# Causal attention with a sparse expert layer: keys split in the first head's stack, and the last half pair's W_O product made per job and token by token

**Profiler page.** One profiled execution on the slowest core, in us unless ns is written; L12 is line 12 of the kernel. 1 busy time (PEld: TensorE's weight loads), 2 busy tenths in 40 slices (PEclk: granted clock), 3 DMA queues, 4 the chain that ended last, 5 costly groups with the idle time before them and its releaser, 6 DMA issues.

```text
span 730.9 us, 15008 instructions
## 1 busy us (share of the span) xinstructions
PE 697.1 (95%) x4849; PEld 603.2 (83%) x4849; DVE 628.2 (86%) x1392; ACT 565.7 (77%) x1311; POOL 490.0 (67%) x496
## 2 busy tenths in 40 slices
PE   7879999899999999999999999999999999999984
PEld 6669999778888888888888888888887888888773
DVE  8967777689999999999999999989898989999882
ACT  5925555478888888898889888888888888888861
POOL 5464444166878786868786868695868585868661
PEclk9889999999999999999999999999999999999997
DMA  7614722153536261707080807161616161625001
GB/s 226 172 47 115 169 59 53 40 116 70 126 66 137 50 147 45 165 20 178 15 178 14 183 21 161 36 160 36 146 44 152 36 146 37 149 52 130 5 20 43
DMA packets 53947, 68.76 MB, mean 94 GB/s; under 512 B 7312, under 2 KB 28144, under 8 KB 53872
## 3 DMA queue, kind: packets, MB, share of 16 engines
q1 hardware_dynamic: 51568, 63.09, 37.3%
q0 software_dynamic: 2304, 4.72, 2.7%
HBM read 12.73 MB, written 4.72 MB: 24 GB/s over the span
## 4 chain that ended last, share of the span: by engine, by line
PE 80%; DVE 9%; DMA 4%; POOL 3%; issue 2%; ACT 1%; SPq 1%; ACTq 0%
PE ps_big L1236 18%; PE ps_mid L1270 16%; PE ps_z L1289 7%; PE ps_z L1290 6%; DMA k_st<-k_parts 4%; PE ps_misc L1101 3%; PE ps_misc L1103 3%; PE ps_misc L1102 3%; PE ps_big L1190 2%; PE ps_big L1289 2%; PE ps_big L1290 2%; PE ps_big L1233 2%; PE ps_z L1215 2%; PE ps_z L1214 2%; PE ps_misc L1119 2%; DVE neg_max L998 2%
## 5 line engine op out<-in xcount | busy, mean ns | idle before, releaser
L609 POOL TENSOR_TENSOR probs<-probs,rden 128x1024 f32<-128x1024 f32 (+7 forms) x256 | 290.9, 1149 | 131.3 <-DVE rden L1033 130.3
L998 DVE TENSOR_REDUCE neg_max<-ps_big 128x1 f32<-128x1024 f32 (+7 forms) x256 | 192.5, 752 | 34.8 <-PE ps_big L1236 31.1
L779 ACT ACTIVATE pT_hi<-ps_mid 128x512 fp32r<-128x512 f32 (+3 forms) x384 | 181.7, 491 | 50.9 <-PE ps_mid L1270 46.7
L1236 PE MATMUL ps_big<-k_st,q_st 128*128 128x512 f32 (+2 forms) x768 | 207.9, 380 | 6.2 <-DMA k_st<-k_parts 3.3
L1044 DVE TENSOR_TENSOR pT_lo<-ps_mid,pT_hi 128x512 fp32r<-128x512 f32 (+3 forms) x384 | 203.6, 545 | 7.8 <-ACT pT_hi L779 6.8
L766 ACT ACTIVATE probs<-ps_big,neg_max 128x1024 f32<-128x1024 f32 (+7 forms) x256 | 190.2, 743 | 16.8 <-DVE neg_max L998 14.2
L1270 PE MATMUL ps_mid<-ident,probs 128*128 128x128 f32 x1152 | 175.0, 274 | 4.7 <-DVE pT_lo L1044 3.4
L1270 PEld LDWEIGHTS ps_mid<-ident,probs 128*128 128x128 f32 x1152 | 137.1, 141 | 27.6 <-issue 8.6
L1236 PEld LDWEIGHTS ps_big<-k_st,q_st 128*128 128x128 f32 x768 | 119.6, 194 | 10.9 <-DMA k_st<-k_parts 4.1
L1289 PE MATMUL ps_z<-pT_hi,v_st 128*128 128x256 f32 x448 | 118.6, 297 | 0.4 <-DVE pT_lo L1044 0.4
L1290 PE MATMUL ps_z<-pT_lo,v_st 128*128 128x256 f32 x448 | 111.7, 281 | 0.0
(11 more groups left out here) (210 smaller groups left out, 1269.6 us busy)
## 6 DMA issues: line engine op xcount, KB each, us to landing
k_st<-k_parts SPq DMA_DIRECT2D x128, 256.0 KB
q_st<-q_parts SPq DMA_DIRECT2D x128, 128.0 KB
y_dram<-y_sb SPq DMA_DIRECT2D x40, 64.0 KB
raw_gu<-in_L_ffn_Wg_dram SPq DMA_DIRECT2D x9, 176.0 KB, 3.2
raw_gu<-in_L_ffn_Wu_dram SPq DMA_DIRECT2D x9, 176.0 KB, 3.3
raw_d<-in_L_ffn_Wd_dram SPq DMA_DIRECT2D x9, 128.0 KB, 3.2
res<-in_L_attn_x_dram SPq DMA_DIRECT2D x4, 256.0 KB, 3.7
xn_dram<-xn SPq DMA_DIRECT2D x4, 256.0 KB, 3.0
```

The lines of the kernel that those rows point to most:

```text
L609: pool.tensor_tensor(rows, rows, col.to_broadcast([P, width]), ALU.mult).then_inc(normed, 1)
L779: nc.scalar.activation(pT_hi[:, t:t + 2 * tiles - 1:2, :], ps_mid[:, bank, 0:tiles * P].rearrange("p (t q) -> p t q", t=tiles), ACT.Copy). ...
L998: nc.vector.tensor_reduce(neg_max[:, n:n + 1], ps_big[:, n % 2, off:off + width], AX_X, ALU.max, negate=True).then_inc(max_done, 1)
L1236: ins = nc.tensor.matmul(ps_big[:, n % 2, c0:c1], w, k_st[half][h][:, part, c0 - off:c1 - off], start=part == 0 and not masked, stop=part ...
```

**Old kernel.**

| | before |
|---|---|
| time, median of 3 runs | 732.14 us (731.33 to 734.3) |
| the profiled execution's own time | 732.96 us |
| its span | 730.9 us |
| granted TensorE clock, mean | 0.983 |
| busy, share of the span | PE 95%, DVE 86%, ACT 77%, POOL 67% |
| chain that ended last | PE 80%, DVE 9%, DMA 4%, POOL 3%, issue 2% |
| DMA engines, q1 | 37.3% of 16 engines, 63.09 MB |

**Task.**

```python
# x (2, 1024, 128); 16 heads of 64; 9 experts of width 352, the best 2 for each token
xn = layernorm(x)
K, Q, V = (einsum('bpd,ihd->biph', xn, W) for W in (W_K, W_Q, W_V))
scores = einsum('biph,biqh->biqp', K, Q)             # causal mask, then / sqrt(64)
attn = softmax(where(tril, scores, -1e10) / 8)
z = einsum('biph,biqp->biqh', V, attn)
attn_out = einsum('bqf,df->bqd', z_flat, W_O)        # z_flat: the 16 heads side by side
ffn_out = sum over the 2 best experts e of cw[t, e] * (silu(xn Wg[e]) * (xn Wu[e])) Wd[e]
out = x + attn_out + ffn_out
```

**Change tried.** Keys. VectorE and GpSimd write the two parts of the projected keys straight into the first head's stack (`k_st[b][0]`, where rows 64 to 127 hold the second head's keys for the moment). Two transfers copy those rows into both halves of the second head's stack; when both have landed, a third copies rows 0 to 63 over rows 64 to 127 of the first stack. Before, four transfers went from `k_parts` to the stacks. For `k1` the third transfer is issued after those of `q0`, for `k0` at once, with SyncE's queue waiting for the two before it.

The last half pair (pair 7, batch 1). Its z is not summed: each bank is rounded and split as it is, with the products of V's hi and lo on different partitions, and multiplied by W_O rows that stand twice (`wo_twice`), so that the product sums them. z is the stationary operand there, so the result has tokens on partitions and is added straight to `res`. It is made in six groups, two of two jobs and four of one job. The sums of batch 1 up to pair 6 are transposed from `acc` at the places `k1` and `q0` of this half pair, those of batch 0 at `wo` and `t0`. The gathered expert rows come in another order (batch 1 first), and the output goes in two transfers of 256 KB and four of 128 KB.

```diff
         z_sum = [sb(f"z_sum{j}", [P, BLK]) for j in range(QB)]
         z_hi = [sb(f"z_hi{j}", [P, BLK], F32R) for j in range(QB)]
         z_lo = [sb(f"z_lo{j}", [P, BLK], F32R) for j in range(QB)]
+        wo_twice = sb("wo_twice", [P, 2, 2, D], F32R)
...
-        TURNS = [(b, j) for b in range(BATCH) for j in OUTS]
+        LAST = (PAIRS - 1, 1)
+        TURN_AT = {"k1": (1, 1), "q0": (1, 0), "wo": (0, 1), "t0": (0, 0)}
+        TURNS = [TURN_AT[name] for name in MISC_ORDER if name in TURN_AT]
+        LAST_Z = [(0, 2), (1, 3), (4,), (5,), (6,), (7,)]
+        LAST_OUT = [2, 1, 3, 0]
...
-        def part_views(name):
+        def last_z(n):
+
+            bank = z_bank[LAST_Z[n][0] % 2]
+            if n < 2:
+                j = 1 - n
+                return bank, z_hi[j][:], z_lo[j][:]
+            m = JOBS[LAST_Z[n][0]][1]
+            at, cols = (m % 2) * 2 * P, slice(m * 2 * P, (m + 1) * 2 * P)
+            return bank[:, at:at + 2 * P], q_parts[:, 0, cols], q_parts[:, 1, cols]
+
+        def last_acc(m):
+
+            bank = {3: ps_big[:, 0, 0:BLK], 2: ps_big[:, 0, BLK:2 * BLK], 1: ps_big[:, 1, 0:BLK], 0: ps_misc[:, :]}[m]
+            return bank.rearrange("p (t two d) -> p t two d", t=2, two=2)
...
+        def part_views(name, b_next=None):
 
             c = int(name[1])
-            t = q_parts if name[0] == "q" else k_parts
+            t = q_parts if name[0] == "q" else k_parts if b_next is None else k_st[b_next][0]
...
+            def load_twice():
+
+                for h in range(2):
+                    w = W_O[:, (2 * PAIRS - 2 + h) * DH:(2 * PAIRS - 1 + h) * DH]
+                    for half in range(2):
+                        sp.dma_start(raw_qkv[:, h, half * DH:(half + 1) * DH], w).then_inc(twice_in, 16)
...
+            def move_keys(p, b, name):
+
+                cols = slice(int(name[1]) * BLK, (int(name[1]) + 1) * BLK)
+                for half in range(2):
+                    dst = slice(DH * half, DH * (half + 1))
+                    sp.dma_start(k_st[b][1][dst, :, cols].bitcast(F32), k_st[b][0][DH:P, :, cols].bitcast(F32)).then_inc(moved[name], 16)
+
+            def repeat_keys(p, b, name):
+
+                cols = slice(int(name[1]) * BLK, (int(name[1]) + 1) * BLK)
+                sp.wait_ge(moved[name], 32 * (2 * p + b))
+                sp.dma_start(k_st[b][0][DH:P, :, cols].bitcast(F32), k_st[b][0][0:DH, :, cols].bitcast(F32)).then_inc(stacked[name], 16)
+
             def stack(p, b):
 
                 before, made = (p, 0) if b == 1 else (p - 1, 1)
@@ -472,9 +514,16 @@
                     if name[0] not in "qk":
                         continue
                     wait(sp, *part_done(before, made, name))
+                    if name[0] == "k":
+                        move_keys(p, b, name)
+                        if name != "k1":
+                            repeat_keys(p, b, name)
+                        continue
                     for h in range(2):
                         for half in range(2):
                             stack_part(b, name, h, half)
+                    if name == "q0":
+                        repeat_keys(p, b, "k1")
...
             def iteration(p, last):
+                wait(sp, proj_filled, proj_count(p - 1, 1, "wqkv"))
+                if last:
+                    load_twice()
                 if not last:
-                    wait(sp, proj_filled, proj_count(p - 1, 1, "wqkv"))
                     load_qkv(p + 1)
...
             for b, j in TURNS:
-                sp.wait_ge(out_made, turn_count(b, j))
-                g = QB * b + j
-                sp.dma_start(out_tiles[:, g * TPB:(g + 1) * TPB, :], res[:, g * TPB:(g + 1) * TPB, :]).then_inc(out_sent, 16)
-            sp.wait_ge(out_sent, 16 * TB)
+                if b == 0:
+                    sp.wait_ge(out_made, turn_count(b, j))
+                    sp.dma_start(out_tiles[:, j * TPB:(j + 1) * TPB, :], res[:, j * TPB:(j + 1) * TPB, :]).then_inc(out_sent, 16)
+            for n, m in enumerate(LAST_OUT):
+                sp.wait_ge(last_made, n + 1)
+                tiles = slice(QT + 2 * m, QT + 2 * m + 2)
+                sp.dma_start(out_tiles[:, tiles, :], res[:, tiles, :]).then_inc(out_sent, 16)
+            sp.wait_ge(out_sent, 16 * (QB + len(LAST_OUT)))
...
+            def y_tile(p, k):
+
+                return (QT + 2 * p + k % 2) % TT
...
-                if s % 8 == 0:
-                    fetch_y(p, s // 8)
-                if s % 8 == 5:
-                    add_y(p, s // 8)
+                apart = 8 if p < PAIRS - 1 else 4
+                if s % apart == 0 and s < 4 * apart:
+                    fetch_y(p, s // apart)
+                if s >= 5 and (s - 5) % apart == 0 and s - 5 < 4 * apart:
+                    add_y(p, (s - 5) // apart)
...
             def split_part(p, b, name):
 
                 pool.wait_ge(part_rounded, pooled_count(p, b, name))
-                raw, hi, lo = part_views(name)
+                raw, hi, lo = part_views(name, 1 - b)
                 pool.tensor_tensor(lo, raw, hi.bitcast(F32), ALU.subtract).then_inc(pool_split, 1)
...
-                    if kind == "Z" and live:
+                    if kind == "Z" and live and (at, b) != LAST:
...
+            def round_last(n):
+
+                bank, hi, _ = last_z(n)
+                act.wait_ge(pv_done, pv_count(*LAST, LAST_Z[n][-1]))
+                if n < 2:
+                    act.wait_ge(o_ready, o_count(PAIRS - 1, 0, 1 - n))
+                else:
+                    act.wait_ge(stacked["q0"], 64 * 2 * PAIRS)
+                    act.wait_ge(stacked["q1"], 64 * 2 * PAIRS)
+                nc.scalar.activation(hi, bank, ACT.Copy).then_inc(last_rounded, 1)
...
-                    if not live:
+                    if (at, b) == LAST:
+                        if kind == "C" and arg == "wqkv":
+                            round_twice()
+                        if kind == "Z" and live:
+                            round_last({"0": 0, "1": 1, "2": 4, "3": 5}[arg])
+                        if kind == "C" and arg == "wo":
+                            round_last(2)
+                        if kind == "C" and arg == "t1":
+                            round_last(3)
+                    if not live or (at, b) == LAST and kind in "ZY":
...
                 if name[0] in POOLED and p >= 0:
-                    dve.wait_ge(stacked[name], 64 * (2 * p + b + 1))
-                    raw, hi, _ = part_views(name)
+                    dve.wait_ge(s_ready, UPH * (2 * p + b))
+                    raw, hi, _ = part_views(name, b_next)
                     nc.vector.tensor_copy(hi, raw).then_inc(part_rounded, 1)
                     return
...
+            def split_last(n):
+
+                bank, hi, lo = last_z(n)
+                dve.wait_ge(last_rounded, n + 1)
+                nc.vector.tensor_tensor(lo, bank, hi.bitcast(F32), ALU.subtract).then_inc(last_split, 1)
+
+            def add_last(n, part):
+
+                m = LAST_OUT[n]
+                tiles = slice(QT + 2 * m, QT + 2 * m + 2)
+                if part == 0:
+                    dve.wait_ge(last_ready, n + 3)
+                    dve.wait_ge(out_made, turn_count(1, m // 2))
+                else:
+                    dve.wait_ge(last_added, n + 1)
+                nc.vector.tensor_tensor(res[:, tiles, :], last_acc(m)[:, :, part, :], res[:, tiles, :], ALU.add).then_inc((last_added, last_made)[part], 1)
...
+                    if (at, b) == LAST:
+                        if kind == "C" and arg == "wqkv":
+                            split_twice()
+                        if kind == "C" and arg in TURN_AT:
+                            add_x(*TURN_AT[arg])
+                        if kind == "C" and arg == "wo":
+                            split_last(2)
+                        if kind == "Z" and arg in "01":
+                            split_last(int(arg))
+                    if not live or (at, b) == LAST and (kind == "Z" or arg[0] == "o"):
...
-            for j in TURN_LATE:
-                add_x(0, j)
-            for j in OUTS:
-                add_x(1, j)
+            split_last(3)
+            add_last(0, 0)
+            add_last(0, 1)
+            split_last(4)
+            add_last(1, 0)
+            split_last(5)
+            add_last(1, 1)
+            add_last(2, 0)
+            add_last(2, 1)
+            add_last(3, 0)
+            add_last(3, 1)
...
             def scores(p, n):
 
                 half, (h, i) = n // UPH, UNITS[n % UPH]
-                seen = {u[1] // TPB for u in UNITS[:n % UPH]}
-                for c in range(i // TPB + 1):
+                for c in range(2):
                     if n % UPH == 0:
-                        pe.wait_ge(stacked[f"k{c}"], 64 * (2 * p + half + 1))
+                        pe.wait_ge(stacked[f"k{c}"], 64 + 16 * (2 * p + half))
                         pe.wait_ge(stacked[f"q{c}"], 64 * (2 * p + half + 1))
+                    if n % UPH == 1:
```

(98 more changed lines are left out.)

**Estimate beforehand.** The prediction took TensorE (95% busy) to bound the attention body and one dependent chain the end: 732.1 - 6.5 (end) + 2.0 (keys) - 0.3 (last transfer) = 727.3 us, 8 times in 10 between 722.5 and 733.

**Effect.** The kernel now needs 1.4% less time.

| | before | after |
|---|---|---|
| median | 733.22 us (731.33 to 737.22, 4 runs) | 723.23 us (721.45 to 724.33, 4 runs) |
| ratio, 95% interval | 1 | 0.9855 (0.983 to 0.9881) |
| the profiled execution, its span | 732.96 us, 730.9 us | 724.33 us, 722.4 us |

The change gains 10.0 us (8.7 to 12.5 by the interval), twice the 4.8 us of the prediction, within its range of 722.5 to 733.

A forecast was written before the change was run, and what follows sets the result against it.

The forecast's parts named there:

- a loss of 2.0 us: Key hand-overs in the attention body: 0.2 us added for some ten of fifteen, 2 us more time.
- The end is a dependent chain of 11.7 us, mostly one engine at a time, and becomes 3.5 to 4 us: Kernel's end, after the last job: one round, one split, four matmuls and about three adds remain, some 3.5 to 4 us.
- The added groups of W_O matmuls ahead of it cost 1 to 1.5 us: TensorE ahead of the end: three more groups, 12 to 16 matmuls, cost 1 to 1.5 us net of waits they fill.
- the sum: Whole kernel: 732.1 - 6.5 (end) + 2.0 (keys) - 0.3 (last transfer) = 727.3 us.
- A smaller last transfer gives up to 0.3 us: Kernel's end: a smaller last transfer saves up to 0.3 us beside the net 6.5 us.
- the forecast of 6.8: Kernel's end: net 6.5 us saved, with up to 0.3 more from a smaller last transfer.
- The key transfers take about as long; the hand-overs cost 2 us: Key hand-overs: two transfers 5.2 to 5.5 us, third 3 to 4, beside 8.8 for four before; 2 us added.
- the 0.2 us added for some ten hand-overs: Key hand-overs in the attention body: an allowance on some ten of fifteen, 2 us in all.
- The forecast of 8.2 to 9.5 us in all: Key hand-overs: two transfers together, then one that waits for both, beside 8.8 us for four issued together.
- A quarter less of key traffic gives nothing by itself: Key transfers: moving a quarter fewer bytes saves no time by itself.
- The way to the other side: Key hand-overs: third transfer lands 2 us later, all fifteen half pairs wait, +22 us, 745 us; chance of slower 0.13.

**Why the time fell by more than was predicted.**

The prediction held in its direction and its range (727.3 us, 722.5 to 733; measured 723.2). The main cause of the gain is the end of the kernel: with the new last half pair alone and the old transfers of keys the kernel took 727.24 us beside 733.8 (6.9 us less by the ratio of 0.9906), and in the traces of before and after the stretch from the last probabilities x V matmul to the last add shrank from 11.69 to 3.06 us. The keys alone gave 2.5 us more by their ratio of 0.9966 (731.0 beside 733.8; between 1.1 and 4.0). They are also where most of the miss lies: a loss of 2.0 us was forecast for them, which makes 4.5 of the 5.2 us by which the gain was underrated.

- **"The end is a dependent chain of 11.7 us, mostly one engine at a time, and becomes 3.5 to 4 us."** Right in mechanism, a little too long in size: it took 3.06 us. After the last job only one round (0.39 us), one split and the adds remain; the adds of earlier jobs had been done on the way, and VectorE works almost without a gap.
- **"The added groups of W_O matmuls ahead of it cost 1 to 1.5 us."** Too much: the last matmul starts 0.75 us later counted from the last half pair's first exp. Before, TensorE had stood idle 1.26 us there, between two transposes of `acc` through the same bank, and 0.35 us for a split; the new groups partly lie in such gaps.
- **The clock was not in the sum.** In the old end the granted clock was 0.63 of full speed on average: TensorE had waited 3.03 us for the split of z, and from about 720.0 us on the clock was at 0.50. In the new end it is 1.00. With idle time filled by unread matmuls, the old end took 10.03 us instead of 11.69, and 0.57 us of that is a wait behind those matmuls: so an estimated 1.7 to 2.2 of the 8.6 us come from the clock, the rest from the shorter chain. The time of that kernel (733.1 beside 733.8 us, ratio 0.9959 to 1.0011) does not show this by itself. The Trainium skill (TensorE: Matmul & The Clock Gate, Part 1: The HAM clock gate) says that the default state of the clock is throttled and that activity releases it; the traces here agree, with 0.50 behind the idle stretch and 1.00 where it was filled.
- **"A smaller last transfer gives up to 0.3 us."** From the last add to the end of the span it was 2.74 us and is 2.22: 0.5 us. In all, the end is worth 8.63 - 0.75 + 0.52 = 8.4 us in the two traces. By the times of the kernel with the new last half pair alone it is 6.9 us (4.6 to 9.1), close to the forecast of 6.8.
- **"The key transfers take about as long; the hand-overs cost 2 us."** The first half was right, the second is the step that failed: the 0.2 us added for some ten hand-overs are not there, and the kernel with the keys alone was 2.5 us faster. The four transfers had been judged by one hand-over that landed 8.8 us after the split's end, a late one; most landed after 7.3 to 7.8 us. With three transfers most landed after 7.5 to 7.8 us: the two together and their issue took 4.5 us (forecast 5.2 to 5.5) and the third 3.0 (forecast 3 to 4). The forecast of 8.2 to 9.5 us in all would have made every half pair wait, since TensorE is ready for the keys after 7.6 to 7.8. The Trainium skill (SBUF — State Buffer, The DMA setup-cost knee) gives a fixed cost of about 2 us and, over all partitions, a rate of 436 GB/s; with the about 218 GB/s that the same page has for 64 partitions, 256 KB make an estimate of 3.2 us. The third transfer here took 3.0.
- **"A quarter less of key traffic gives nothing by itself."** It pays for the serial wait. With the keys alone changed and one more transfer of 256 KB for `k0` whose result nothing reads, so with the old volume and the new wait, most landings came after 8.7 to 9.1 us, 1.2 us later, every half pair waited, and the kernel was 20.7 us slower (751.75 us). With 32 KB in that transfer it was about 8.4 us slower by the ratios (741.32 us, beside 734.6 for the kernel before in the same runs). Why the two sides do not just cancel, and 2.5 us are gained, stays open: the usual hand-over is no shorter than before, and the waits of the late ones vary between traces by as much (1.4 to 3.3 us in three traces with four transfers, 2.0 and 0.4 us in two with three).
- **The way to the other side** (a third transfer 2 us late, every half pair waiting, +22 us) did not occur. Its time of 745 us does not follow from its own terms: 732.1 - 6.8 + 22 is 747.3. The size was well judged: with the 256 KB more, waits of 0.9 to 1.8 us at each of fifteen places went with about 20 us.

**What to carry to other kernels.**

A drain in which each step is a single engine's turn is worth restructuring by the job, so that only the last job's round, split and adds come after the last matmul; a low clock on the engine that idled there came on top here. For a transfer inside a steady loop, compare its landing with the start of the instruction that needs it, in the iterations where nothing waits: if a landing later by one issue would miss it, each issue slot and each transfer on that path is priced once per iteration, even though the waits shown today are few. Then a serial wait may be paid for by one transfer less. And look at more than one hand-over before one of them goes into a sum: the row with the wait is the late one, not the usual one.

**What the runs showed that was not expected.**

- The hand-over of keys has practically no slack in any half pair: where nothing waits in the kernel before, the keys land 0.04 to 0.46 us before the scores start. One more transfer of 32 KB in SyncE's queue, with nothing waiting for its data, cost 8.4 us in fifteen hand-overs, although the profile before shows only four waits.
- The late hand-overs go with a packet of 16 KB in the queue that the profile lists as q8, instruction. These are the queues in the stretch from 1 to 7.5 us after the split's end, in the kernel before, at a hand-over in time (split's end 447.05 us) and at the late one of 591.99 us (packets, MB, share of 16 engines):

```profile
q1 hardware_dynamic: 576, 1.05, 75.9%
q0 software_dynamic: 32, 0.07, 3.7%
```

```profile
q1 hardware_dynamic: 575, 1.05, 75.4%
q0 software_dynamic: 32, 0.07, 3.8%
q8 instruction: 1, 0.02, 1.3%
```

In the kernel before exactly the four late hand-overs have such a packet in that stretch. In five traces (before, after, the keys alone, the last half pair alone, the old end with unread matmuls) 52 hand-overs have none, and their keys landed at most 7.82 us after the split's end. The other 23 have one, which took 0.9 to 1.4 us, and in 17 of them the keys landed later, after 7.83 to 9.1 us. In the kernel after, four of its five packets started 4.3 to 5.0 us after the split's end, about where the third transfer takes over from the first two, and did no harm. So its few waits may in part be luck in where these packets fell. That the packet is the cause is argued from this coincidence; no run moved it.

- With four transfers between SBUF tiles of 64 partitions in flight the DMA engines were full (windows view of before; the last two columns are DMA share and GB/s). A gather of expert rows (q0) has about 33 of the 256 GB/s; the packets and MB of the second stretch by queue are shown below it:

```profile
594.00:596.00 2.00, 2.00 (x17) 1.82 (x15) 1.59 (x6) 1.56 (x3) 1.98 (x3) 1.00 0.98 184
596.00:598.00 2.00, 2.00 (x14) 1.62 (x13) 1.96 (x3) 1.92 (x6) 2.00 (x2) 1.00 1.01 256
...
q1 hardware_dynamic: 249, 0.45, 88.6%
q0 software_dynamic: 32, 0.07, 12.4%
```

The Trainium skill (SBUF — State Buffer, Door 1: The DMA port swizzle, in the table of rates by partitions) has about 218 GB/s as the asymptote of one transfer over 64 partitions; the four at once, to both halves of the partitions, moved 184 and about 224 GB/s here, so together hardly more than that.
